# Storing the spectral coefficients twice, raw and scaled, in a two-layer convolution and Laplace-operator kernel

**Profiler page.** One profiled execution on the slowest core, in us unless ns is written; L12 is line 12 of the kernel. 1 busy time (PEld: TensorE's weight loads), 2 busy tenths in 40 slices (PEclk: granted clock), 3 DMA queues, 4 the chain that ended last, 5 costly groups with the idle time before them and its releaser, 6 DMA issues. The chain is left out here.

```text
span 7619.1 us, 203737 instructions
## 1 busy us (share of the span) xinstructions
PE 5910.6 (78%) x84496; PEld 5152.8 (68%) x84496; DVE 5217.5 (68%) x8747; ACT 3417.7 (45%) x4761; POOL 1808.6 (24%) x675
## 2 busy tenths in 40 slices
PE   0018888888888888888832777787778499999999
PEld 0017778777777777777732666676667488888888
DVE  8946555555655565555589999999999555555555
ACT  0014444445444444444412676677677333333333
POOL 4712211212212222112102445445444000000000
PEclk9989999999999999999976999999999799999999
DMA  8745455554555555555401443343343355666654
GB/s 349 319 94 108 83 95 98 99 100 90 87 100 103 94 105 87 91 98 103 86 24 59 155 157 142 150 157 146 146 157 146 112 166 166 174 174 172 172 168 143
DMA packets 925164, 1004.58 MB, mean 132 GB/s; under 512 B 65071, under 2 KB 903343, under 8 KB 903471
## 3 DMA queue, kind: packets, MB, share of 16 engines
q1 hardware_dynamic: 924334, 992.40, 49.5%
HBM read 587.44 MB, written 404.82 MB: 130 GB/s over the span
## 5 line engine op out<-in xcount | busy, mean ns | idle before, releaser
L809 POOL TENSOR_TENSOR X<-raw_x,X 128x2048 f16<-128x2048 f32 x192 | 686.2, 3574 | 2617.3 <-ACT raw_x L933 2617.3
L850 PE MATMUL psV<-ws,X 128*128 128x96 f16 x24768 | 1099.7, 208 | 199.9 <-issue 89.0
L850 PEld LDWEIGHTS psV<-ws,X 128*128 128x128 f16 x24768 | 1090.2, 99 | 208.2 <-issue 96.1
L1485 PEld LDWEIGHTS psX<-HL,SB 128*128 128x128 f16 x24384 | 792.5, 100 | 339.4 <-issue 311.7
L1485 PE MATMUL psX<-HL,SB 128*128 128x64 f16 x24384 | 820.2, 196 | 225.2 <-DVE SB L1305 182.8
L945 ACT ACTIVATE halves<-psV 128x480 f32<-128x480 f32 (+2 forms) x544 | 312.7, 575 | 1124.7 <-PE psV L850 800.2
L1419 POOL TENSOR_TENSOR V<-D,rstd 128x1024 f32<-128x1024 f32 x256 | 556.7, 2175 | 908.8 <-DVE SB L1305 908.8
L719 DVE TENSOR_TENSOR U<-psV,halves 128x480 f32<-128x480 f32 (+1 forms) x576 | 503.5, 964 | 389.1 <-ACT halves L945 389.1
L1696 PEld LDWEIGHTS psB<-inv,Zr 128*128 128x128 f32 x4096 | 618.1, 191 | 52.6
L1451 PE MATMUL psG<-T,bd 128*128 128x64 f16 x12288 | 421.7, 198 | 276.5 <-DVE bd L1287 152.2
L1696 PE MATMUL psB<-inv,Zr 128*128 128x128 f32 x4096 | 622.1, 274 | 0.0
(11 more groups left out here) (283 smaller groups left out, 9903.2 us busy)
## 6 DMA issues: line engine op xcount, KB each, us to landing
raw_x<-in_x SPq DMA_DIRECT2D x1248, 128.0 KB, 5.1
x_in<-in_x SPq DMA_DIRECT2D x32, 4096.0 KB, 12.4
coef<-U SPq DMA_DIRECT2D x128, 1024.0 KB, 9.2
D<-coef SPq DMA_DIRECT2D x64, 2048.0 KB, 12.9
coef<-D SPq DMA_DIRECT2D x64, 2048.0 KB, 8.2
G<-coef SPq DMA_DIRECT2D x128, 1024.0 KB, 10.7
out<-O SPq DMA_DIRECT2D x128, 1024.0 KB, 4.4
raw_x<-in_x SPq DMA_DIRECT2D x160, 48.0 KB, 2.1
```

The lines of the kernel that those rows point to most:

```text
L809: pool.tensor_tensor(Xs[1][:, j0:j1, 1:W + 1], raw_x[:, c % 2, 0:j1 - j0], Xs[0][:, j0:j1, 1:W + 1], ALU.subtract).then_inc(normed, 1)
L850: mm = pe.matmul(out[:, (j - j0) * NO:(j - j0 + 1) * NO], Xs[xr][:, j, h * P + dx:h * P + dx + P], ws[wr][:, dx], start=(t + dx == 0), sto ...
L1485: mm = pe.matmul(acc[:, :, b], S[:, p, 2 * (HEADS * (f % 2) + b) + q], column(moving[r][q], b), start=(q + t == 0), stop=(q + t == 3))
```

**Timings so far.**

| what | value |
|---|---|
| median of runs | 7615.78 us |
| the profiled execution, its own time | 7621.01 us |
| its span in the profile | 7619.1 us |
| mean granted TensorE clock | 0.936 |
| busy: TensorE matmul, VectorE, ScalarE, GpSimd | 78%, 68%, 45%, 24% |
| TensorE busy tenths in slices 24 to 32 of 40 (mixing) | 7 7 7 7 8 7 7 4 9 |
| VectorE in the same slices | 8 9 9 9 9 9 9 9 9 |
| DMA busy tenths in the same slices | 4 3 3 4 3 3 4 3 3 |
| GB/s in these slices | 155 157 142 150 157 146 146 157 146 |

**Reference program.**

```python
def _gn(v, G=8, eps=1e-5):          # group norm over channels of a group and all pixels
...
x = x + conv(_gn(x))                # layer 0: 3x3, 16 channels, weights mixed per sample from 4 sets
# layer 1, on v = _gn(x); x is (32, 16, 256, 256)
alpha = fft2(v)
A = 1 / (omega1 - weights_pole1);  Bm = 1 / (omega2 - weights_pole2)
S = einsum('ikpq,oikp,xikq->oxik', weights_residue, A, Bm)
out1 = einsum('biox,oxik->bkox', alpha, S)
C = einsum('biox,oikp->bikpx', alpha, A)
D = einsum('bikpx,xikq->bikpq', C, Bm)
out2 = einsum('bikpq,ikpq->bkpq', D, weights_residue)
x1 = ifft2(out1).real
x2 = einsum('kbpq,bipz,biqx->kizx' in two steps, out2, exp(pole1 ty), exp(pole2 tx)).real
x = x + x1 + x2 / Nx / Ny
```

**Patch.** The scaled coefficients are now made in the wave stage: after the raw store, GpSimd multiplies `U` in place, and a second store writes it to a new tensor `spec`. The mixing stage loads both tensors; `V` comes from `spec` by DMA, 64 columns at a time, and its scaling by GpSimd is gone. Since `V` now has another order of elements, ScalarE's rounding and VectorE's subtraction are each split into two instructions that read it in steps. In the wave stage `wave_y` follows `wave_x` at a distance of six rather than four, and the statistics and the pole terms come after all of `wave_y`; ScalarE's normalization of the next sample is placed elsewhere.

```diff
-LAG_Y, LAG_E, LAG_M = 4, 9, 10
-SUM_AT = NG
+LAG_Y, LAG_E, LAG_M = 6, 13, 14
+SUM_AT = NG + LAG_Y - 1
...
+                if not isinstance(n, int) or n + 2 < B:
+                    load(n + 2, 0, 2)
+                for t in range(2):
+                    sp.wait_ge(v_scaled, 2 * n + t + 1)
+                    for h in range(2):
+                        dst = io["spec"][h, t * P:(t + 1) * P, :, bass.ds(n, 1), :].rearrange("p i o k -> p (i o) k")
+                        sp.dma_start(dst, Cv(s)[:, t, :, P * h:P * (h + 1)]).then_inc(v_stored, 16)
...
                     if g == 0:
-                        dve.wait_ge(c_stored, 64 * n + 64)
+                        dve.wait_ge(v_stored, 64 * n + 64)
...
+                pool.wait_ge(g_ok, n + 2)
+                pool.wait_ge(c_stored, 64 * n + 64)
+                for t in range(2):
+                    v = Cv(s)[:, t].rearrange("p (g i) k -> p g (i k)", g=NG)
+                    pool.tensor_tensor(v, v, rv[:].rearrange("p (g o) -> p g o", o=1).broadcast_to([P, NG, 2 * 256]), ALU.mult).then_inc(v_scaled, 1)
...
-                        if g == 0:
-                            pe.wait_ge(col_ok, n + 1)
...
-                        for i in range(2):
-                            for tx in range(2):
+                        for tx in (1, 0):
+                            if g == 0 and tx == 0:
+                                pe.wait_ge(col_ok, n + 1)
+                            for i in range(2):
...
-                        if (g, h) == (NG - 3, 0):
+                        if (g, h) == (NG - 1, 1):
                             act.wait_ge(var_ok, n + 1)
...
-NORM_AFTER = tuple(("rows", q, 0) for q in range(3, 7)) + tuple(("wave_y", g, 1) for g in range(NG))
+NORM_AFTER = tuple(("rows", q, 0) for q in range(3, 7)) + tuple(
+    (kind, g, 0) for kind, steps in (("wave_x", (1, 2, 5, 6)), ("pole_y", (0, 1, 3, 4))) for g in steps)
...
+            def load_values(g, u):
+                src = io["spec"][u // 2].rearrange("(g r) i b k -> g (r i) b k", r=KG)[bass.ds(g, 1)].rearrange("o p b k -> (o p) b k")
+                a = 64 * (u % 2)
+                sp.dma_start(V[u % 2][:], src[:, :, a:a + 64]).then_inc(v_in[u % 2], 16)
...
-                dve.tensor_tensor(plane(hl[:, 1, 1]), V[x][:], plane(hl[:, 0, 1]), ALU.subtract).then_inc(h_low, 1)
+                for f in range(2):
+                    ins = dve.tensor_tensor(pairs(hl[:, 1, f, 1:3]), spectrum(u, x, f), pairs(hl[:, 0, f, 1:3]), ALU.subtract)
+                ins.then_inc(h_low, 1)
                 dve.wait_ge(h_low, X + 1)
-                dve.tensor_scalar(hl[:, :, 0, :, 0], hl[:, :, 1, :, 1], -1.0, None, ALU.mult).then_inc(h_ok, 1)
+                dve.tensor_scalar(hl[:, :, :, 0], hl[:, :, :, 2], -1.0, None, ALU.mult).then_inc(h_ok, 1)
...
-                act.activation(plane(high_low[x][:, 0, 1]), V[x][:], ACT.Identity).then_inc(h_high, 1)
+                for f in range(2):
+                    ins = act.activation(pairs(high_low[x][:, 0, f, 1:3]), spectrum(u, x, f), ACT.Identity)
+                ins.then_inc(h_high, 1)
...
-            def normal(g, s, u, x):
-
-                if u % 2 == 0 and x == 0:
-                    pool.wait_ge(d_in[2 * s + u // 2], loaded(g, s))
-                pool.wait_ge(s_spread, 2 * (NU * g + u) + x + 3)
-                by = rstd[:].rearrange("p (a n b) -> p a n b", a=1, b=1).broadcast_to([P, 16, B, 2])
-                pool.tensor_tensor(V[x][:].rearrange("p (k n e) -> p k n e", n=B, e=2), spectrum(g, s, u, x), by, ALU.mult).then_inc(v_ok, 1)
```

More of the change, by code:

```diff
@@ L557, in wave_phase @@
         sm = sb("sm", [P, 8, NG])
-        r2, zc = sb("r2", [P, NG]), sb("zc", [P, C])
+        r2, rv, zc = sb("r2", [P, NG]), sb("rv", [P, NG]), sb("zc", [P, C])
         psV = ctx.enter_context(nc.psum_tensor("psV", [P, 2, 2, 512], F32))
@@ L574, in wave_phase @@
         m_filled, m_used, g_ok, r_done, rr_ok, rr_stored, c_stored = (sem(s) for s in ("m_filled", "m_used", "g_ok", "r_done", "rr_ok", "rr_stored", "c_stored"))
+        v_scaled, v_stored = sem("v_scaled"), sem("v_stored")
         block = ctx.enter_context(nc.Block())
@@ L626, in _ @@
                         sp.dma_start(keep["res_rows"][a:a + 16, :, m], io["res"][:, :, m, p]).then_inc(rows_in, 16)
+            load(1, 0, 2)
             def body(n, s, last):
-                if not last:
-                    load(n + 1, 0, 2)
                 sp.wait_ge(rr_ok, n + 1)
@@ L646, in _ @@
             sp.wait_ge(rr_stored, 16 + 16 * (B + 1))
-            sp.wait_ge(c_stored, 64 + 64 * B)
+            sp.wait_ge(c_stored, 64 * B)
+            sp.wait_ge(v_stored, 64 + 64 * B)
         @block.vector
@@ L767, in body @@
                 dve.reciprocal(r2[:], sm[:, 6]).then_inc(scale_ok, 1)
-                dve.tensor_copy(keep["std2"][:, bass.ds(n, 1), :], sm[:, 6:7])
+                lk(dve.tensor_scalar(sm[:, 0], sm[:, 6], 1.0 / H_SCALE, None, ALU.mult))
+                dve.reciprocal(rv[:], sm[:, 0])
                 if not last:
@@ L914, in _ @@
             act.sem_inc(c_emptied, 2)
-            act.sem_inc(c_stored, 64)
+            act.sem_inc(v_stored, 64)
             def norm(n, c, part):
@@ L955, in body @@
                         half(n, s, NGR + g, 512)
+                        if not last and (kind, g, h) in NORM_AFTER:
+                            norm(n + 1, *divmod(NORM_AFTER.index((kind, g, h)), 2))
                     if kind not in ("wave_y", "pole_y"):
@@ L982, in chunk_end @@
     return (CHUNKS[c][1] - 1) // JB + 1
-NORM_AFTER = tuple(("rows", q, 0) for q in range(3, 7)) + tuple(("wave_y", g, 1) for g in range(NG))
+NORM_AFTER = tuple(("rows", q, 0) for q in range(3, 7)) + tuple(
+    (kind, g, 0) for kind, steps in (("wave_x", (1, 2, 5, 6)), ("pole_y", (0, 1, 3, 4))) for g in steps)
 assert len(NORM_AFTER) == 2 * len(CHUNKS) and all(3 + 2 * c >= chunk_end(c) - 1 for c in range(2))
 PRE_LINKS = 6
-DVE_LINKS = 27
+DVE_LINKS = 28
 KG = 8
@@ L1037, in pole_sums, with mixing_tables @@
             link(dve.scalar_tensor_tensor(out=out, in0=t[5], scalar=m1, in1=t[4], op0=ALU.mult, op1=ALU.subtract))
-def mixing_tables(nc, io, keep, A16, T16, back, lift, rstd, same):
+def mixing_tables(nc, io, keep, A16, T16, back, lift, same):
     with ExitStack() as ctx:
@@ L1147, in _ @@
             split(v(T32), most_x[:, 0].rearrange("p (a b o) -> p a b o", a=1, o=1).broadcast_to([P, C, P, 2]), v(T16[:, 0]), v(T16[:, 1]))
[L1148 to L1151, removed]
         @block.scalar
@@ L1187, in mixing_phase @@
         T16 = sb16("T16", [P, 2, C * P * 2])
-        back, lift, rstd = sb("back", [P, NGRP * NU]), sb("lift", [P, 1]), sb("rstd", [P, B])
+        back, lift = sb("back", [P, NGRP * NU]), sb("lift", [P, 1])
         same = sb16("same", [P, 16])
-        mixing_tables(nc, io, keep, A16, T16, back, lift, rstd, same)
+        mixing_tables(nc, io, keep, A16, T16, back, lift, same)
         D = [sb(f"D{r}", [P, B, P]) for r in range(4)]
-        high_low = [sb16(f"HL{r}", [P, 2, 2, 2, 2, HEADS * B]) for r in range(2)]
-        V = [sb(f"V{r}", [P, 32 * B]) for r in range(2)]
+        high_low = [sb16(f"HL{r}", [P, 2, 2, 3, HEADS * B]) for r in range(2)]
+        V = [sb(f"V{r}", [P, B, 64]) for r in range(2)]
         Sc = [sb16(f"Sc{r}", [P, 2, 2 * UB, 32]) for r in range(2)]
@@ L1207, in mixing_phase @@
         s_filled, s_high, s_rest, s_low, s_spread, s_corner = (sem(x) for x in ("s_filled", "s_high", "s_rest", "s_low", "s_spread", "s_corner"))
-        h_high, h_low, h_ok, v_ok, mixed, out_ok, rows_ready = (sem(x) for x in ("h_high", "h_low", "h_ok", "v_ok", "mixed", "out_ok", "rows_ready"))
+        h_high, h_low, h_ok, mixed, out_ok, rows_ready = (sem(x) for x in ("h_high", "h_low", "h_ok", "mixed", "out_ok", "rows_ready"))
+        v_in = [sem(f"v_in{r}") for r in range(2)]
         block = ctx.enter_context(nc.Block())
@@ L1215, in half_block, with spectrum, pairs @@
             return D[2 * s + u // 2][:, :, a:a + 32]
[L1217 to L1223, removed]
+        def spectrum(u, x, f):
+            a = 32 * x + 16 * f
+            return V[u % 2][:, :, a:a + 16].rearrange("p n (k e) -> p k n e", e=2)
+        def pairs(t):
+            return t.rearrange("p c (k n e) -> p (c k) n e", n=B, e=2)
         def loaded(g, s):
@@ L1236, in load @@
                 sp.dma_start(D[2 * s + h][:], rows(g, h)).then_inc(d_in[2 * s + h], 16)
+            def load_values(g, u):
+                src = io["spec"][u // 2].rearrange("(g r) i b k -> g (r i) b k", r=KG)[bass.ds(g, 1)].rearrange("o p b k -> (o p) b k")
+                a = 64 * (u % 2)
+                sp.dma_start(V[u % 2][:], src[:, :, a:a + 64]).then_inc(v_in[u % 2], 16)
+            load_values(0, 0)
+            load_values(0, 1)
             load(0, 0, 0)
             load(0, 0, 1)
+            sp.wait_ge(h_low, 2)
+            load_values(0, 2)
             load(1, 1, 0)
             def body(g, s, last):
-                for h in range(2):
```

(25 more changed lines are left out.)

**Forecast.** The prediction took VectorE to bound the mixing stage, with TensorE next. It summed 7,616 - 225 (mixing stage) - 130 (wave stage) + 25 (tail) to about 7,290 us, range 7,150 to 7,470.

**Effect.** Change in run time: -3.0%.

The changed kernel takes 7392.59 us (median of three runs, 7377.1 to 7400.31) against 7615.78 before: a ratio of 0.9703, 95% interval 0.9675 to 0.9732, or 223 us less.

A forecast was written before the change was run, and what follows sets the result against it.

The forecast's parts named there:

- 225 us from the mixing stage: Mixing stage: each of 256 half units gets 0.88 us shorter, from 7.08 to 6.2 us, gaining 225 us.
- 130 from the wave stage: Wave stage: later transforms fill TensorE's 7.35 us idle per sample; less new GpSimd scalings, net 4 us a sample, 130 us.
- 25 for a tail: After the last sample of the wave stage: its scaling and storing add about 25 us.
- VectorE gets its time back: Mixing stage: GpSimd's scaling shuts VectorE out about 1.35 us per half unit; about 1.0 returns, split subtraction costs 0.15.
- A half unit comes to 6.2 us, close to TensorE's bound: Mixing stage: relieved VectorE takes 6.2 us a half unit; TensorE, busy about 5.5 us, is the next bound.
- the scalings shut VectorE out at the start of the next sample: Wave stage: GpSimd's two new scalings, perhaps 9 us each, can block VectorE as the next sample starts.
- The way to slower: Mixing stage: 134 MB more in 256-byte pieces could set the pace at about 2,200 us, kernel 7,850; slower 0.10.

**Why the time fell within the range, though the gain came from the other stage.**

**The main cause.** The kernel became 223 us shorter (7615.78 to 7392.59 us) because of the new order of the wave stage. With that order alone, and nothing scaled or stored twice, the kernel took 7369.79 us, 246 us less than the kernel before beside it (7616.06). The order lets the remaining transforms in y run while VectorE sums the statistics; TensorE's 206.0 us of waiting for these sums and 53.5 us for the first pole term, between 600 and 3500 us, are gone. The rest of the change, the coefficients stored twice, cost 1.7 us a sample in the wave stage (97.6 us against 95.9) and 11 us between the stages, and gave back 18 us in the mixing stage (1769.7 us against 1788.0).

**The stages: sum right in sign, two terms mis-sized.** The prediction was 225 us from the mixing stage, 130 from the wave stage, less 25 for a tail: 330 us and a time of 7,290. Measured were 24, 207 and a tail of 11. The time lay within the range of 7,150 to 7,470 because the two errors were of opposite sign: that was luck.

**VectorE gets its time back: right.** The prediction read VectorE's long subtraction and negation in the mixing stage as VectorE being shut out while GpSimd scales. With the scaling gone from the mixing stage, the negation went from 1127 ns to 427, and VectorE's busy time in 800 us from 756.93 to 620.73, or 1.2 us per half unit; 1.0 had been predicted, less 0.15 for the split subtraction. (Eight of GpSimd's twelve operations make 0.9 of the 1.35 us of shutting out, not 1.0.) The Trainium skill (SBUF — State Buffer, Who interferes with whom) says that a VectorE instruction in a two-port mode, or one with two SBUF inputs, contends with a GpSimd instruction that reads SBUF for a shared port pair, which is locked exclusively. These durations agree.

**"A half unit comes to 6.2 us, close to TensorE's bound": the step that failed.** TensorE's bound was taken from its busy time, about 5.5 us a half unit. (The page has 7 7 7 8 7 7 7 8 4 for TensorE in slices 24 to 32, not the digits of the table above, whose rows of VectorE and GB/s begin three slices and one slice early; the share of 0.7 to 0.8 stands.) Its waits for nothing visible, 150.4 us in the mixing stage already before, were not counted, and the new traffic was only asked whether it would set the pace as data. It held up TensorE's instructions instead: these waits, which end 1.1 to 1.7 us after a packet of instructions has landed, rose to 332.6 us, 1.3 us a half unit, and a half unit took 6.9 us. With the loads of the scaled values cut to slivers, and the engines' instructions unchanged, the waits were 229.6 us and the mixing stage took 1622.2 us, 6.3 us a half unit: near the 6.2 predicted, once the traffic is gone. With the full loads, but no engine reading or awaiting them, it took 1776.5, like the changed kernel's 1769.7. So the traffic took back some 150 us of what VectorE gained. The Trainium skill (Runtime: NRT & Kernel Launch, Instruction fetch mechanics) has instructions refilled by DMA in blocks of 256, at a cost it calls mostly hidden. The block agrees with 257 instructions a packet here; the cost was not hidden, with 332.6 us of such waits at a DMA share of 0.78.

**The wave stage: mechanism right, gain too small.** The prediction took 7.35 us a sample for TensorE's idle time ahead of the statistics and set some 3 us a sample against it for the new scalings. It left out the second wait, for the first pole term (53.5 us over 28 samples, 1.9 each), which the order removes too, and the scaling (7.0 us an instruction, not 9) and second store cost only 1.7 us a sample. The order alone was worth 8.4 us a sample (104.3 to 95.9): 9.3 for the two waits and 1.7 for TensorE's shorter busy time, at a granted clock of 0.97 against 0.94, less 2.7 that other waits grew, most of it the wait for instructions at the start of the convolution. That the scalings shut VectorE out at the start of the next sample came as foreseen: a copy of 11 numbers took 5.10 us, and TensorE waited 33.6 us in all for VectorE at that place.

**The way to slower: its premise was wrong.** The prediction feared that loads in pieces of 256 bytes would cost several times what the kernel before pays, and named its pieces as 512 bytes. (Its terms for that case add up to about 7,900 us, not 7,850.) In the mixing stage before, 8064 packets carried 117.44 MB in 800 us, 14.6 KB each. The new loads are indeed of 256 bytes. An estimate from the DMA time of the two kernels in 800 us (37.8% and 77.9% of 16 engines), with the large packets priced as before: 235,280 small packets took about 5,090 us of one engine, 21.6 ns each. That is 11.8 GB/s an engine, against 24.3 for the large ones: half the rate, and not enough to set the pace.

**Open.** Whether the number of packets or the bytes hold up the instructions was not separated, and larger pieces of the scaled values were not tried. What delays an instruction packet before it starts is not shown.

**What to carry to other kernels.**

When a slow engine is relieved by moving its work into memory traffic, the next bound need not be the other engine's busy time. Look at that engine's waits for nothing visible, and see whether they end soon after a packet of the instruction queue lands. Here they did, and they grew with the traffic (229.6 to 332.6 us). Add them to the engine's busy time before calling it the next bound. A change with two halves should be timed with each half alone: here the order of the work gave all of the 223 us, and the doubled storage nothing measurable.

**What the runs showed of the hardware.**

TensorE's program comes in packets of 16.4 KB, 257 instructions each on average, and TensorE waits for them: 152 of its 156 waits for nothing visible in the mixing stage end 1.1 to 1.7 us after a landing. They cost 0.9 us a half unit at a DMA share of 0.44 (loads cut to slivers) and 1.3 at 0.78. A jump back of the loop in the mixing stage cost TensorE 5.4 to 5.6 us of such waits with the new loads and without them (81.6 to 83.9 us for 15 jumps). Loads that no engine reads cost as much as loads that are read: 1776.5 us against 1769.7 for the mixing stage. An instruction of VectorE on 11 numbers, 0.17 us in the median, took 5.10 us beside a scaling of GpSimd and ended with it. A queue that waits for each small load to land is a dependence of its own: with unneeded loads of 256 KB put in that way, the queue stood for 646.8 of 800 us and the mixing stage took 2302 us instead of 1794.
